# A gated delta-rule attention core between two MoE layers: the head reordered, the next block's products moved by 3, 2, 1 chunks in the first three blocks

## The chip, the cores and the metric

The kernel runs on one core of a Trainium2 chip. The metric is device time in microseconds of one execution, the median of several; smaller is better. The engines are TensorE (PE), VectorE (DVE), ScalarE (ACT), GpSimd (POOL) and the sync engine SP, which here issues DMAs. Each runs its own instruction queue in order, and they meet in semaphores alone.

## The reference

Tokens x are 8 sequences of 512 rows of 128 floats. Three residual parts follow each other; the change touches the second.

```python
x = x + 0.5 * ffn(layernorm(x))      # 8 experts, top 2, capacity 512
x = x + attn(layernorm(x))
x = x + 0.5 * ffn(layernorm(x))

def attn(x):                          # 16 heads of 8
    q = silu(x @ Wq); k = l2_norm(silu(x @ Wk)); v = x @ Wv
    gk = log_sigmoid(x @ Wf1 @ Wf2);  gamma = -sigmoid(x @ Wgamma)
    a = k * gamma[..., None] * exp(gk)
    def step(S, (qt, kt, vt, at, gkt)):
        S = S * exp(gkt)[..., None]
        sab = einsum('bhk,bhkv->bhv', at, S)
        S = S + kt[..., None] * (sab[..., None, :] + vt[..., None, :])
        return S, einsum('bhk,bhkv->bhv', qt, S)
    o = scan(step, 0, ...)            # 512 steps in time
    o = o * sigmoid(x @ Wog1 @ Wog2)
    o = (o - mean(o)) * rsqrt(var(o) + 1e-5) * norm_w
    return o @ Wo
```

## The kernel before, in words

Between the two FFNs stands `attention_core` (L897). It cuts time into 8 blocks (`NBK`) of 64 steps, and a block into 16 chunks (`NCH`) of 4 steps (`C`), for all 8 sequences at once. The recurrence is written in chunks: within a chunk the 4 steps are solved beforehand, so that a chunk needs the state S only three times.

**The recurrence.** For chunk c of block i: VectorE `form_E` (L1626) multiplies Y and the decay with the state; TensorE `add_YS` (L1197) adds the result to a bank that ScalarE has filled with X (`x_to_bank`, L1316, two chunks a bank); VectorE `new_state` (L1645) multiplies the bank by K_bar and reduces it to the next state. `form_E2` (L1635) multiplies the states with Z for the outputs, 4 chunks later (`LAG`), and TensorE's `collect` (L1205) sums them into the bank po, read by `add_O` (L1653).

**The products of block j = i+1** have to be ready by then. GpSimd: `products_a` (k decayed, and a times it: pa), `start_Y` (decays), `products_b` (q times k decayed: pb), `solve_Y`, `outputs` (Z and O; its steps 0, 1, then `gamma_f`, then 2, 3), last `gate_o`. TensorE sums pa over a head in `pa13_pass`, `pa2_pass`, and pb in `pb2_pass`, `pb0_pass`, `pb13_pass`. ScalarE spreads those sums into A and B (`spread_out`, L1309); pb13 uses the bank that B2 is read from, so it waits for B2. VectorE solves X in five or six steps (`solve_X`, L1610) from A and v. ScalarE's `halves` (L1348) copies X out in two halves, which SP stores in DRAM and loads back spread over partitions (`X_spread`), and copies X for GpSimd (`X_copied`). `outputs` waits for X_copied and for B's last part (act2 "pb13").

**The projections of block b = i+2:** k, q, norm, gamma, f passes on TensorE, each followed by a function on ScalarE (Silu, Sqrt, Sigmoid: a change of function may need a table load); `inverse_norms` on VectorE, spread by ScalarE (`inv_spread`, L1411), turned by TensorE (`kinv_pass`), multiplied by VectorE (`make_k`); `v_pass`; and `og_pass` for the gate of block j.

**Rows.** The 4 quarters of the tokens get the last FFN contribution (`add_rank`; quarters 0, 1 on VectorE, 2, 3 on GpSimd), statistics, a scale (`root`, L1327, on ScalarE), are normalised (`normalise`, L1331, 8 activations), transposed by TensorE (`turn`, L1098, one of 8 half quarters) and copied (`columns`, L1342).

**The order** of each engine's queue is written out by hand. All four engines run the same loops, i from -2 to 7 and c from 0 to 15, and within a chunk each has a list of what stands at which c: first the recurrence of block i, then the parts for b and j. On TensorE, pa13 stands at c = 2, pa2 at 3, pb2, pb0, pb13 at 5, 6, 7, gamma at 9, f at 10, kinv at 11 and 12, og at 13, v at 15. On ScalarE, A at 3, K_bar at 5, norm at 6, B2 and B0 at 7, halves and B13 at 8, gamma, f at 9, 10, the spread norms at 11, gate at 13, the first x_to_bank of the next block at 14. On VectorE, solve_X at 5 to 8 and inverse_norms at 7 and 10 come between form_E and new_state of their chunk. Whatever waits in such a place holds up all that stands behind it. In block 7 the same places hold the output's statistics and scales, and GpSimd's `add_attention` adds the projected outputs to x. `keep_clock` (L1230) gives TensorE work in block 7 that nothing uses.

## Time and profile before

| | before |
|---|---|
| median of 3 runs | 819.88 us (818.74 to 820.22) |
| profiled execution, its time | 818.47 us |
| its span | 816.7 us |
| mean granted TensorE clock | 0.885 of full |
| PE busy (share of span) | 577.5 us (71%) |
| VectorE busy | 463.4 us (57%) |
| ScalarE busy | 312.5 us (38%) |
| GpSimd busy | 558.8 us (68%) |

The profile is of one execution, whose time is its span and a further 1.8 us around it. Times in timelines are from the start of the span. A line of a timeline is: start, duration, engine, line of the kernel, operation, output<-input, shapes, count; in brackets the idle time of the engine just before it and what released it. Operations of one group that follow each other are merged in one line with their count, and a duration is then of all of them. Helper lines stand for their callers: L1081 is every matmul of the core by `mm`, L1307 every function. form_E is L1633, new_state L1649 and L1651, form_E2 L1643.

### The profile page before, as it was taken

How to read it: one execution, taken by the hardware profiler on the slowest of the kernel's cores; microseconds unless marked ns; L12 is line 12 of the kernel's file. 1: busy time of each engine (PE TensorE's matmuls, PEld its weight loads, DVE VectorE, ACT ScalarE, POOL GpSimd, SP SyncE). 2: the span in 40 equal slices, each digit the busy share in tenths (PEclk: the TensorE clock that was granted, in tenths of full speed). 3: DMA queues.
4: the chain of work that ended last, by engine and by line, in shares of the span. 5: the costliest groups of instructions: out<-in, count | busy, mean ns of one | idle time of the engine just before them, and what ended most of it. 6: DMA issues, size and time to landing. Idle time of an engine off the chain costs nothing. (4 is left out here: it accounts for less than half of the span.)

```text
span 816.7 us, 9147 instructions
## 1 busy us (share of the span) xinstructions
PE 577.5 (71%) x2735; PEld 405.1 (50%) x2735; DVE 463.4 (57%) x1183; ACT 312.5 (38%) x610; POOL 558.8 (68%) x574
## 2 busy tenths in 40 slices
PE   4606999994476668787787878776790059999950
PEld 3604787773233435454445445554580027777740
DVE  6694212222842587888887888999868512121134
ACT  3512323361357465453645462531150122332620
POOL 1777777456368969798887989845225777776562
PEclk9999999997666699999998999999965569999985
DMA  9923545731404040405040413220121134556517
GB/s 311 405 73 116 167 129 162 209 104 40 101 0 116 0 101 16 116 1 116 1 116 8 109 31 86 53 64 1 28 76 35 51 112 140 155 150 191 147 36 209
DMA packets 79120, 83.35 MB, mean 102 GB/s; under 512 B 7540, under 2 KB 67619, under 8 KB 76000
## 3 DMA queue, kind: packets, MB, share of 16 engines
q1 hardware_dynamic: 70880, 66.49, 29.5%
q0 software_dynamic: 8192, 16.29, 5.9%
q8 instruction: 22, 0.36, 0.2%
q14 instruction: 26, 0.21, 0.1%
HBM read 53.90 MB, written 29.36 MB: 102 GB/s over the span
## 5 line engine op out<-in xcount | busy, mean ns | idle before, releaser
L1081 PE MATMUL att_ps_u<-att_Y_S,constants 128*128 128x256 f32 x256 | 94.4, 452 | 67.1 <-DVE att_Y_S L1633 65.8
L1081 PEld LDWEIGHTS att_ps_u<-att_Y_S,constants 128*128 128x128 f32 x256 | 41.8, 201 | 128.5 <-DVE att_Y_S L1633 125.0
L310 POOL DMA_INDIRECT dispatched_rows<-xnT,second_slot x64 | 62.3, 974 | 40.8 <-DVE second_slot L707 21.6
L319 POOL DMA_INDIRECT expert_outputs<-first_y,first_put_rows x64 | 63.7, 995 | 36.3 <-DVE first_y L807 19.4
L310 POOL DMA_INDIRECT dispatched_rows<-xnT,first_slot x64 | 62.4, 975 | 36.4 <-issue 18.9
L319 POOL DMA_INDIRECT expert_outputs<-second_y,second_put_rows x64 | 63.7, 995 | 32.5 <-issue 17.6
L1649 DVE TENSOR_TENSOR att_Y_S<-att_ps_u,att_K_bar 128x256 f32<-128x256 f32 x128 | 54.1, 422 | 51.2 <-PE att_ps_u L1081 50.5
L586 ACT ACTIVATE second_hT<-second_bank 128x512 f32<-128x512 f32 x64 | 38.2, 597 | 98.7 <-PE second_bank L448 98.7
L1081 PE MATMUL att_ps_o<-att_Z_S,constants 128*128 128x256 f32 x256 | 75.3, 394 | 0.0
L586 ACT ACTIVATE first_hT<-first_bank 128x512 f32<-128x512 f32 x64 | 38.2, 597 | 79.5 <-PE first_bank L448 79.5
L1651 DVE TENSOR_REDUCE att_ps_states<-att_Y_S 128x64 f32<-128x320 f32 x128 | 63.4, 495 | 4.4
L1633 DVE TENSOR_TENSOR att_Y_S<-att_Y_and_decay,att_ps_states 128x320 f32<-128x320 f32 x128 | 62.3, 487 | 5.0
L464 PEld LDWEIGHTS second_bank<-second_w,second_hT 128*128 128x128 f32 x512 | 59.5, 192 | 7.2 <-issue 7.2
L464 PEld LDWEIGHTS first_bank<-first_w,first_hT 128*128 128x128 f32 x512 | 59.5, 192 | 7.2 <-issue 7.2
L807 DVE COPY second_y<-second_bank 128x512 f32<-128x512 f32 x16 | 11.1, 692 | 91.2 <-PE second_bank L464 91.2
L807 DVE COPY first_y<-first_bank 128x512 f32<-128x512 f32 x16 | 11.1, 692 | 90.6 <-PE first_bank L464 90.6
L448 PE MATMUL first_bank<-first_xT,first_w 128*128 128x512 f32 x128 | 59.1, 606 | 2.8 <-issue 2.8
L464 PE MATMUL second_bank<-second_w,second_hT 128*128 128x128 f32 x512 | 59.6, 275 | 0.0
L464 PE MATMUL first_bank<-first_w,first_hT 128*128 128x128 f32 x512 | 59.6, 275 | 0.0
L448 PE MATMUL second_bank<-second_xT,second_w 128*128 128x512 f32 x128 | 58.3, 599 | 0.0
L1325 ACT ACTIVATE att_ps_u<-att_X_spread 128x512 f32<-128x512 f32 x64 | 38.9, 609 | 42.7 <-DVE att_Y_S L1649 42.0
L1081 PEld LDWEIGHTS att_ps_o<-att_Z_S,constants 128*128 128x128 f32 x256 | 50.7, 199 | 7.9 <-DVE att_Z_S L1643 0.2
(320 smaller groups left out, 1248.6 us busy)
## 6 DMA issues: line engine op xcount, KB each, us to landing
att_X_spread<-spread_columns SPq DMA_DIRECT2D x16, 1024.0 KB, 6.9
first_w<-in_L_ffn_w SPq DMA_DIRECT2D x32, 256.0 KB, 3.4
second_w<-in_L_ffn_w SPq DMA_DIRECT2D x32, 256.0 KB, 3.3
xnT<-expert_outputs SPq DMA_DIRECT2D x12, 512.0 KB, 6.9
dispatched_rows<-first_expert_rows SPq DMA_DIRECT2D x4, 1024.0 KB, 8.9
expert_outputs<-first_expert_rows SPq DMA_DIRECT2D x4, 1024.0 KB, 15.2
first_expert_rows<-dispatched_rows SPq DMA_DIRECT2D x16, 256.0 KB, 4.0
second_expert_rows<-dispatched_rows SPq DMA_DIRECT2D x16, 256.0 KB, 4.0
```

The costliest lines, as they stand in the source:

```text
L310: nc.gpsimd.indirect_dma_start(out=g.xe_dram, out_offset=bass.IndirectOffsetOnAxis(ap=R.slot[:, k, t:t + 1], axis=0), in_=xn[:, t, :], in_ ...
L319: nc.gpsimd.indirect_dma_start(out=g.y_dram, out_offset=bass.IndirectOffsetOnAxis(ap=put[:, n:n + 1], axis=0), in_=y[:, u, j, :], in_offse ...
L448: nc.tensor.matmul(ps_h[f][:, :], w1s[:, r % 4, f * P:(f + 1) * P], xT[:, u, :], start=True, stop=True).then_inc(up_done, 1)
L464: ins = nc.tensor.matmul(ps_y[u][:, j * P:(j + 1) * P], hT[:, u, f, j * P:(j + 1) * P], w2s[:, r % 4, f, :], start=(f == 0), stop=(f == NF ...
L586: nc.scalar.activation(hT[:, r % 2, f, :], ps_h[f][:, :], ACT.Gelu_apprx_tanh).then_inc(h_ready, 1)
L807: V.tensor_copy(y[:, r % NY, :, :], ps_y[r % 2][:, :].rearrange("p (j d) -> p j d", j=NJ)).then_inc(y_ready, 1)
L1081: return nc.tensor.matmul(out, w, x, start=start, stop=stop, skip_group_check=not (start and stop))
L1325: nc.scalar.activation(pc[m % 2][:, :, :, :], Xs[:, h, :, :, lo:lo + 2 * C], ACT.Copy).then_inc(x_in, 1)
L1633: V.tensor_tensor(Es[:, :, :, :], chunk(YF[:, i % 2], c, C + 1), states(n, C + 1), ALU.mult).then_inc(E_ready, 1)
L1649: V.tensor_tensor(Es[:, :, :, 0:C], u, chunk(Kbar[:, i % 2], c, C), ALU.mult).then_inc(R_ready, 1)
L1651: V.tensor_reduce(S[:, (n + 1) % SLOTS], Es[:, :, :, :], AX, ALU.add).then_inc(state, 1)
```

## The change

It moves instructions to other places in the queues; no operation of the mathematics changes. `late(i)` is new: 3, 2, 1 for i = 0, 1, 2, else 0. With it:

- TensorE: pa13, pa2, pb2, pb0, pb13 stand at c = 2, 3, 4, 5, 6 plus late(i). open_banks comes before turn(0). In i = -1 the k, q and norm passes of block 1 all come at c = 4, behind pa13 and pa2. turn(4), turn(5) move from i = -1 to i = 0, c = 4 and 7; turn(6), turn(7) from i = 0 to i = 1, c = 10 and 12, into another bank, where turn(6) waits for B of block 2.
- ScalarE: A at 3, K_bar at 5, B2 and B0 at 6, B13 at 7, each plus late(i); halves at 8, in the first three blocks at 10, 9, 9, with the copy of X for GpSimd ahead of the two halves. The end of decay is copied behind B13. q's Silu stands at 1 + late(i). normalise(2) moves to i = 0, c = 1, normalise(3) to i = 1, c = 7, with columns(4) to (7) at their turns. In i = -2, -1 root moves from c = 6, ahead of norm, to c = 8, behind it; for block 0 the norms are spread ahead of f. x_to_bank of the next block's first chunks is at 15 where late(i) > 0.
- GpSimd: products_b comes ahead of start_Y; outputs waits for X_copied only at its second product; add_rank(2) and (3) are gone from it.
- VectorE: add_rank(2) and (3) are done here; solve_X is at 4 to 8, in other steps (shifted by late(i), up to 10); inverse_norms' first part at 9 rather than 7; make_k(1) in block 0, behind form_E of chunk 0. In block 7 output_variance(2) and its scales move two and one chunks later, and the measuring of sums is spread otherwise.

The semaphore counts that go with the moved turns and passes change too (q pass of block 1 waits for A of block 0, pb0 of block 0 for q of block 1). `silu_k`, `silu_q` and `spread_norms` hold what stood in line before.

```diff
+        flat_po = po[:, :, :].rearrange("p b t -> p (b t)")
+        turn_bank = [p1[0], p1[1], p2[0], p2[1], flat_po, flat_po, p2[1], p2[1]]
...
+        def late(i):
+            return {0: 3, 1: 2, 2: 1}.get(i, 0)
...
             def turn(n):
                 pe.wait_ge(rows_ready, n // 2 + 1)
-                if n in (3, 5):
-                    wait(pe, act2, act2_count(0, "pb13") if n == 5 else 0)
-                if n >= 6:
-                    pe.wait_ge(cols_ready, 7 if n == 7 else 5)
+                if n == 6:
+                    pe.wait_ge(act2, act2_count(2, "pb13"))
+                if n in (5, 7):
+                    pe.wait_ge(cols_ready, n)
...
             def pa2_pass(j):
-                if exists(j + 1):
+                if j == 0:
+                    pe.wait_ge(act1, act1_count(0, "f"))
+                elif exists(j + 1):
                     pe.wait_ge(act1, act1_count(j + 1, "q"))
...
+            open_banks()
             turn(0)
             turn(1)
-            open_banks()
...
                         if c == 4:
-                            norm_pass(b, (1, 2))
-                        if c == 5:
+                            if b == 1:
+                                k_pass(b)
+                                q_pass(b)
+                            norm_pass(b, range(4) if b == 1 else (1, 2))
+                        if c == 5 and b != 1:
                             norm_pass(b, (3,))
...
-                            if i == -1:
-                                turn(4)
-                                turn(5)
-                        if i == 0 and c in (10, 12):
+                        if i == 0 and c in (4, 7):
+                            turn(4 if c == 4 else 5)
+                        if i == 1 and c in (10, 12):
                             turn(6 if c == 10 else 7)
...
-                        if c == 2:
+                        if c == 2 + late(i):
                             pa13_pass(j)
-                        if c == 3:
+                        if c == 3 + late(i):
                             pa2_pass(j)
-                        if c == 5:
+                        if c == 4 + late(i):
                             pb2_pass(j)
-                        if c == 6:
+                        if c == 5 + late(i):
                             pb0_pass(j)
-                        if c == 7:
+                        if c == 6 + late(i):
                             pb13_pass(j)
...
+            def silu_k(b):
+                wait(act, k_made, b)
+                function(ACT.Silu, flat(kraw[:, :, :]), p1[0][:, :], b, "k")
+                act.wait_ge(act1, act1_count(b, "k"))
+                nc.scalar.activation(flat(k2[:, :, :]), flat(kraw[:, :, :]), ACT.Square).then_inc(k2_ready, 1)
+
+            def silu_q(b):
+                wait(act, ZO_ready, b - 1)
+                function(ACT.Silu, flat(q[:, b % 2]), p1[1][:, :], b, "q")
...
             def halves(j):
                 act.wait_ge(X_solved, j + 1)
+                wait(act, ZO_ready, j)
+                nc.scalar.activation(flat(X[:, :, :]), p2[0][:, :], ACT.Copy).then_inc(X_copied, 1)
                 for h in range(2):
...
-                wait(act, ZO_ready, j)
-                nc.scalar.activation(flat(X[:, :, :]), p2[0][:, :], ACT.Copy).then_inc(X_copied, 1)
...
-                        elif exists(j):
+                        elif exists(j) and not late(i):
                             x_to_bank(j, 0)
+                    if exists(j) and late(i) and c == 15:
+                        x_to_bank(j, 0)
...
+                        if c == 8 and i < 0:
+                            root(i + 4, slice(8, 16) if i == -2 else slice(16, 32))
...
-                        if c == 12 and i < 0:
-                            normalise(i + 3)
-                            columns(2 * i + 6)
-                            columns(2 * i + 7)
-                        if c == 8 and i == 0:
+                        if c == 12 and i == -2:
+                            normalise(1)
+                            columns(2)
+                            columns(3)
+                        if c == 1 and i == 0:
+                            normalise(2)
+                        if i == 0 and c in (4, 7):
+                            columns(4 if c == 4 else 5)
+                        if c == 7 and i == 1:
                             normalise(3)
-                        if c == 10 and i == 0:
-                            columns(6)
-                        if c == 12 and i == 0:
-                            columns(7)
+                        if i == 1 and c in (10, 12):
+                            columns(6 if c == 10 else 7)
                     if exists(j):
-                        if c == 3:
+                        if c == 3 + late(i):
...
+                            if j == 0:
+                                silu_k(1)
+                                silu_q(1)
...
-                        if c == (7 if j == 0 else 8):
+                        if c == (7 if j == 0 else 8 + (late(i) + 1) // 2):
                             halves(j)
-                        if c == 7:
+                        if c == 6 + late(i):
                             act.wait_ge(pass2, pass2_count(j, "pb2"))
...
-                        if c == 8:
+                        if c == 7 + late(i):
                             act.wait_ge(pass2, pass2_count(j, "pb13"))
...
                 for s in steps:
                     n = C - s
                     for h in range(2):
+                        if (s, h) == (0, 1):
+                            pool.wait_ge(X_copied, j + 1)
...
-            add_rank(2)
-            add_rank(3)
             for i in range(-2, NBK):
                 j, b = i + 1, i + 2
                 if exists(j):
                     products_a(j, j % 2)
+                    products_b(j, j % 2)
                     start_Y(j, j % 2)
-                    products_b(j, j % 2)
                     solve_Y(j, j % 2)
...
+            add_rank(2)
+            wide = {4: ((0, 0),), 5: ((0, 1),), 6: ((1, 0),), 7: ((1, 1),), 8: ((2, 0), (2, 1))}
+            dense = {4: ((0, 0),), 5: ((0, 1),), 6: ((1, 0), (1, 1)), 7: ((2, 0), (2, 1))}
+            X_STEPS = {0: wide, 1: {c + 1: v for c, v in wide.items()}, 2: {c + 2: v for c, v in dense.items()},
+                       3: {c + 3: v for c, v in dense.items()}}
...
-                        if c == 7:
+                        if c == 9:
                             inverse_norms(b, 0)
...
-                        if c == 13:
+                        if c == 13 and b != 1:
                             make_k(b, b % 2)
+                        if c == 0 and b == 2:
+                            make_k(1, 1)
                         if c == 15:
                             if i == -2:
-                                dve.wait_ge(pool_added, 2)
+                                add_rank(3)
                                 statistics(3, (2, 3))
...
-                        if c in (6, 7):
-                            output_variance(2, 3, c - 6)
-                        if c in (9, 10):
-                            output_scales(2, 2, 3, c - 9)
-                        if c >= 9:
-                            measure_sums(0 if c < 13 else 1, range(2 * (c - 9), 2 * (c - 8)) if c < 13 else range(2 * (c - 13), 2 * (c - 12)))
+                        if c in (8, 9):
+                            output_variance(2, 3, c - 8)
+                        if c in (10, 11):
+                            output_scales(2, 2, 3, c - 10)
+                        if c in (6, 7, 12, 13):
+                            m = (6, 7, 12, 13).index(c)
+                            measure_sums(0, range(2 * m, 2 * m + 2))
+                        if c >= 14:
+                            measure_sums(1, range(2 * (c - 14), 2 * (c - 13)))
...
-            measure_sums(1, (6, 7))
+            measure_sums(1, range(4, NB))
             measure_sums(2, range(NB))
```

## Rows read from the trace of the kernel before

**Rows 1.** Timeline of VectorE, one undisturbed chunk (start us, us, engine, line).

```profile
308.28 0.49 DVE L1633 TENSOR_TENSOR att_Y_S<-att_Y_and_decay,att_ps_states 128x320 f32<-128x320 f32 x1
...
309.56 0.42 DVE L1649 TENSOR_TENSOR att_Y_S<-att_ps_u,att_K_bar 128x256 f32<-128x256 f32 x1 [0.46 <-PE att_ps_u L1081]
...
310.55 0.49 DVE L1633 TENSOR_TENSOR att_Y_S<-att_Y_and_decay,att_ps_states 128x320 f32<-128x320 f32 x1
```

**Rows 2.** Stretches by block: busy PE, PEld, DVE, ACT, POOL; PEclk, DMA share, GB/s.

```profile
259.60:308.30 48.70, 34.52 (x104) 20.80 (x104) 29.71 (x71) 27.73 (x54) 40.16 (x43) 0.79 0.29 70
308.30:348.60 40.30, 31.12 (x107) 20.05 (x106) 31.77 (x74) 19.42 (x35) 35.33 (x38) 0.92 0.25 60
348.60:387.00 38.40, 30.19 (x108) 18.86 (x106) 31.98 (x75) 19.47 (x35) 34.06 (x37) 0.96 0.27 62
387.00:424.30 37.30, 28.66 (x107) 17.93 (x106) 31.93 (x74) 19.47 (x35) 32.93 (x36) 1.00 0.27 64
424.30:464.50 40.20, 31.27 (x107) 20.05 (x106) 31.78 (x74) 19.41 (x35) 35.16 (x38) 0.92 0.25 59
...
502.90:540.70 37.80, 29.42 (x114) 19.88 (x112) 33.58 (x88) 14.35 (x33) 33.02 (x36) 1.00 0.26 63
540.70:588.90 48.20, 33.58 (x134) 24.88 (x134) 43.69 (x134) 7.05 (x14) 14.19 (x8) 0.96 0.00 1
```

**Rows 3.** Timeline of the head, up to the first new_state.

```profile
215.10 2.18 DVE L1664 SCALAR_TENSOR_TENSOR x_tokens<-gated_outputs,rank_weight,x_tokens 128x128 f32<-128x128 f32 x8
...
219.57 2.22 DVE L1804 TENSOR_TENSOR att_stat_work<-att_stat_work 128x8 f32<-128x8 f32 x1
...
226.12 0.21 ACT L1329 ACTIVATE att_stat_work<-att_stat_work 128x8 f32<-128x8 f32 x1 [2.21 <-DVE att_stat_work L1807]
...
249.24 0.66 ACT L1353 ACTIVATE att_X_halves<-att_ps_stage 128x256 f32<-128x256 f32 x2 [0.90 <-DVE att_ps_stage L1623]
...
265.35 1.11 ACT L1325 ACTIVATE att_ps_u<-att_X_spread 128x512 f32<-128x512 f32 x2
...
267.27 0.42 DVE L1649 TENSOR_TENSOR att_Y_S<-att_ps_u,att_K_bar 128x256 f32<-128x256 f32 x1 [7.18 <-PE att_ps_u L1081]
```

**Rows 4.** Timeline of GpSimd and of TensorE's pa13, blocks 0 and 1.

```profile
268.82 1.28 POOL L1475 TENSOR_TENSOR att_a<-att_k,att_sig_gamma 128x512 f32<-128x512 f32 x1
...
275.00 2.05 PE L1081 MATMUL att_ps_stage<-att_a_k,constants 128*128 128x384 f32 x4 [3.23 <-POOL att_a_k L1484]
...
295.21 1.27 POOL L1531 TENSOR_TENSOR att_ZO<-att_Y_and_decay,att_B 128x512 f32<-128x512 f32 x1 [6.82 <-ACT att_B L1314]
...
309.86 1.27 POOL L1475 TENSOR_TENSOR att_a<-att_k,att_sig_gamma 128x512 f32<-128x512 f32 x1
...
316.06 1.11 PE L1081 MATMUL att_ps_stage<-att_a_k,constants 128*128 128x384 f32 x4 [1.57 <-POOL att_a_k L1484]
```

**Rows 5.** Timeline of single steps in blocks 0 and 3.

```profile
280.58 0.89 ACT L1439 ACTIVATE att_K_bar<-att_k_decayed 128x128 f32<-128x128 f32 x3
...
289.92 3.17 ACT L1338 ACTIVATE att_normalised<-x_tokens,att_stat_work 128x128 f32<-128x128 f32 x8
...
299.10 0.68 PE L1081 MATMUL att_ps_stage<-constants,att_inverse_norms 128*128 128x128 f32 x4 [1.06 <-ACT att_inverse_norms L1411]
...
402.09 0.62 ACT L1314 ACTIVATE att_B<-att_ps_stage 128x256 f32<-128x256 f32 x1
...
404.36 1.03 PE L1081 MATMUL att_ps_stage<-att_q_k,constants 128*128 128x384 f32 x4
...
409.83 1.27 POOL L1531 TENSOR_TENSOR att_ZO<-att_Y_and_decay,att_B 128x512 f32<-128x512 f32 x1 [2.96 <-ACT att_B L1314]
...
410.87 1.28 ACT L1307 ACT_TABLE_LOAD   x1 [1.35 <-PE att_ps_stage L1081]
```

**Rows 6.** Timeline of VectorE in block 7 and in the tail.

```profile
556.44 1.87 DVE L1802 TENSOR_TENSOR output_scales<-output_statistics 128x8 f32<-128x8 f32 x1
...
586.92 0.69 DVE L1655 TENSOR_TENSOR gated_outputs<-att_ps_o,att_ZO 128x512 f32<-128x512 f32 x1 [0.69 <-PE att_ps_o L1081]
```

More of the change, by code:

```diff
@@ L1325, in x_to_bank, with spread_norms @@
                 nc.scalar.activation(pc[m % 2][:, :, :, :], Xs[:, h, :, :, lo:lo + 2 * C], ACT.Copy).then_inc(x_in, 1)
+            def silu_k(b):
[6 more added lines that the diff above has]
+                function(ACT.Silu, flat(q[:, b % 2]), p1[1][:, :], b, "q")
+            def spread_norms(b):
+                act.wait_ge(inv_ready, b + 1)
+                if b:
+                    act.wait_ge(pass1, pass1_count(b - 1, "kinv"))
+                src = norm[:, :, :].rearrange("p n (h o) -> p (n h) o", o=1).broadcast_to([P, 4 * H, HD])
+                nc.scalar.activation(inv[:, :, :].rearrange("p n (h k) -> p (n h) k", k=HD), src, ACT.Copy).then_inc(inv_spread, 1)
             def root(n, s):
@@ L1432, in _ @@
                             spread_out(A, p1[1], 0, 2, -1.0).then_inc(act2, 1)
-                        if c == 4:
-                            act.wait_ge(decay_done, j + 1)
-                            nc.scalar.activation(YF[:, j % 2, :, C:C + 1], decay[:, j % 2, :, C - 1:C], ACT.Copy).then_inc(end_decay_ready, 1)
-                        if c == 5:
+                            if j == 0:
+                                silu_k(1)
+                                silu_q(1)
+                        if c == 5 + late(i):
                             for s in range(C):
@@ L1460, in _ @@
                         output_root(1, slice(0, 2 * NB))
-                    if i == NBK - 1 and c == 7:
+                    if i == NBK - 1 and c == 9:
                         output_root(2, slice(2 * NB, 3 * NB))
@@ L1522, in outputs @@
                     pool.wait_ge(Y_solved, j + 1)
-                    pool.wait_ge(X_copied, j + 1)
                     pool.wait_ge(act2, act2_count(j, "pb13"))
@@ L1547, in gate_o @@
                 G.tensor_tensor(out, out, gate[:, i % 3].rearrange("p (b n) t -> p b (n t)", b=NB), ALU.mult).then_inc(o_ready, 1)
-            def add_rank(q):
-                pool.wait_ge(g.last_rows[q], 16)
-                rows = by_time(g.projected, q)
-                w = g.weight[:, 1, :].rearrange("p (b q o) -> p b q o", q=4, o=1)[:, :, q].broadcast_to([P, NB, D])
-                G.tensor_tensor(rows, rows, w, ALU.mult).then_inc(rank_step, 1)
-                pool.wait_ge(rank_step, q - 1)
-                G.tensor_tensor(by_time(g.x, q), by_time(g.x, q), rows, ALU.add).then_inc(pool_added, 1)
             def add_attention(q):
@@ L1744, in _ @@
                     if exists(j):
-                        for s, part in {5: ((0, 0),), 6: ((0, 1),), 7: ((1, 0), (1, 1)), 8: ((2, 0), (2, 1))}.get(c, ()):
+                        for s, part in X_STEPS[late(i)].get(c, ()):
                             solve_X(j, j % 2, s, part)
                     if exists(b):
-                        if c == 7:
+                        if c == 9:
                             inverse_norms(b, 0)
```

48 lines of the change are left out of this document (18 added, 30 removed).

## The prediction, made blind

> **What bounds it now.** I read the page for the shape, then the timeline around one chunk, then the stretches block by block, then the timeline of the places where a chunk is late. The attention core is one recurrence of 128 chunks, each needing the state of the one before. An undisturbed chunk is in [rows 1]: form_E at 308.28 on VectorE, TensorE's product, new_state from 309.56, the next form_E at 310.55. That is 2.27 us, so a block of 16 chunks costs 36.3 us at least. The bound is this loop through two engines, each of which waits for the other; work beside it is free only while it fits the gaps. The core ends when the last chunk ends, and the second FFN follows it, so a microsecond here is one of the kernel.
>
> [rows 2] give the blocks: from form_E of block 0 to that of block 1 48.7 us, then 40.3, 38.4, 37.3, 40.2, 37.8 for block 6, and 48.2 for block 7 with the tail (block 5 has block 2's 38.4). Some 40 us are above 36.3 a block. I look for who releases the late chunks.
>
> - **Head.** The first new_state starts at 267.27, though form_E ran at 259.62 with VectorE idle 7.18 before it [rows 3]. X was in the bank only after 265.35, because ScalarE's queue held normalise(2) and columns 4, 5 first. Earlier, GpSimd's add_rank and VectorE's small operations collide: L1804, eight elements wide, takes 2.22 us, so root(2) comes at 226.12, and the first norm stands right behind it in ScalarE's queue.
> - **Block 0, chunk 3; block 1, chunk 3.** TensorE waits in its queue at pa13 for GpSimd's pa: idle 3.23 before 275.00 and 1.57 before 316.06 [rows 4]. GpSimd is late because it starts products_a(1) at 268.82 and products_a(2) at 309.86, after the ZO of the block before.
> - **GpSimd** works 33 to 35 us of each of blocks 1 to 6 [rows 2] and waits for B: 6.82 before 295.21, 2.96 before 409.83 [rows 4, 5].
> - **TensorE's clock.** pa13 took 2.05 at 275.00 and 1.11 at 316.06: half and full clock. [rows 2] show 0.79 granted over block 0, 0.92 over blocks 1 and 4, 1.00 over block 3. The blocks that hold a wait are those with the low clock, so a stall costs more than itself; block 4 has one at chunk 3 like block 1's and loses about 1.6 us again in chunks at a low clock.
>
> **The change, part by part.**
>
> *Head.* Removed from ScalarE ahead of the first X: normalise(2) (eight activations, as the 3.17 of [rows 5]) and columns 4, 5 (512 columns each: about 0.6, half of the 1.11 of [rows 3]); from TensorE turn(4), turn(5). root(2) now follows norm(0), so norm(0) waits for TensorE alone: it comes near 223.7 rather than 226.2, and with spread_norms ahead of f, products_a(0) starts 3.5 earlier. add_rank(2), (3) go to VectorE, 2.2 each, under waits. Against it: k(1), q(1) passes, both silus and Kbar now stand ahead of B(0), so halves(0) comes near 249.0 to 250.8 (before 249.24). ScalarE's queue from B13(0) runs: table load 1.28, norm 0.2, root, gamma pass 1.0 to 2.1, table load 1.28, gamma, f, spread, decay (2.3), kinv and og 2.1 to 3.6, gate and x_to_bank 1.2. With B13 done at 247.4 to 252.2, new_state(0) starts at 258 (full clock throughout) to 265.3 (half throughout). The head before was mostly at half, so I take 263.6: **-3.7** (bounds -9, -2). products_a(1) gains 2.4 (bounds 1 to 4).
>
> VectorE's add_rank(3) reads two operands in SBUF while GpSimd multiplies. The row at 219.57 shows 2.22 for eight elements in that case [rows 3], so I count its eight operations as up to one GpSimd op (0.7 to 1.3) late each; X(0) then still ends before ScalarE can copy it. The Trainium skill, SBUF — State Buffer, section on the two separate sides, has such a VectorE op and GpSimd block each other for a whole instruction; the trace agrees. It would hold GpSimd back too, by up to eight of VectorE's 0.27 us.
>
> *Block 0, products slid by 3.* pa13 at chunk 5: GpSimd is ready (266.4 + 6.2 = 272.6, chunk 5 at 274). The stall at chunk 3 (3.9 with its slow pa13) goes, and three slow chunks. **Next late:** pb13 now stands at chunk 9 of TensorE's queue and needs B2, which ScalarE does after gamma(2) of the same chunk. From form_E of chunk 9: add_YS and the gamma pass (about pb13's 1.03) 2.1, load 1.28, gamma 0.6, B2 0.62, pb13 1.03 [rows 5] = 5.7, against 2.8 when the next add_YS is due: **3.0**. Behind it: f, X copy, halves, B13, all before spread_norms, at 11.2 where kinv, in TensorE's queue ahead of chunk 12's add_YS, wants it by 9.8: **1.5**. The row of 299.10 shows kinv waiting 1.06 for it already, just hidden. Small ones 0.3, slow chunks 2.0. From new_state(0) to block 1: 35.0 + 6.8 = 41.8, before 308.3 - 267.3 = 41.0: **+0.8**.
>
> *Block 1, slid by 2, with normalise(3).* GpSimd starts products_a(2) 14.65 (309.86 - 295.21) after B13(1), some 4 us into the block; slid by two chunks (4.5) this doesn't stall. ScalarE from A's end at 14.8: x_to_bank 0.6, load and norm 1.5, normalise(3) 3.17, Kbar 1.35 (its first three copies are 0.89 in [rows 5]), x_to_bank 0.6, B2 0.6 = 22.7. TensorE's pb13 (chunk 8) waits for it; add_YS is due at 21.3, gets away at 23.8: **2.5**. Then gamma (pass, load, 0.6), X copy, halves, B13 end at 30.1; turn(6) at chunk 10 waits for B13 with the add_YS of chunk 11 behind it, due 28.4: **2.5**. Kinv 0.5, small 0.3, slow chunks 2.0: 44.1 against 40.3: **+3.8**.
>
> *Block 2, by 1.* Products_a(3) start 3.3 in: 0.75 at chunk 4, 0.5 at chunk 5 (X waits for A), 0.9 small, 1.2 slow: 39.7 against 38.4: **+1.3**. halves(3) stands behind gamma(4) at chunk 9, so X is copied 5.2 after form_E of chunk 9, and GpSimd, now done early with B, waits for it.
>
> *Block 3, by 0.* That puts products_a(4) 5.2 + 14.6 - 16.9 = 2.9 in, and TensorE allows 0.3: **2.5** at chunk 3. pb13 at chunk 6: form_E of chunk 6 is at 387.0 + 6 x 2.27 = 400.6 and B2 starts at 402.09 [rows 5], because x_to_bank, a load and norm stand ahead. pb13 ends 3.3 after form_E with add_YS due at 2.8: **0.5**, in each block from here. Gone is 0.7 at chunk 7, where two solve steps and the norm shared VectorE's gap. With 0.4 small and 1.2 slow: 40.9 against 37.3: **+3.6**.
>
> *Blocks 4 to 6.* B13 now comes before GpSimd asks: its wait of 2.96 goes, it needs 35.5 a block and runs ahead, no stall at chunk 3. 36.3 + 0.5 + 0.3 + 0.7 slow = 37.8, 37.8, 37.2: **-2.4, -0.6, -0.6**.
>
> *Block 7.* output_variance(2) leaves chunk 6, where L1802 takes 1.87 against GpSimd's add [rows 6]; measure_sums takes its place, waits 0.3 to 0.5 for x_added. Chunks 7 to 10 lose 0.3 each less: **-2.7**. Four bn_stats more (0.4) in the tail are covered by the 0.69 that VectorE idles before add_O [rows 6]; without it they cost 0.4. X_copied waited for later, products_b ahead of Y, and open_banks ahead of turn(0) cost nothing: GpSimd does the same work, and TensorE only waits for rows before turn(0), which VectorE makes; were open_banks late, turn(0) would start later by as much.
>
> Sum: -3.7 + 0.8 + 3.8 + 1.3 + 3.6 - 2.4 - 0.6 - 0.6 - 2.7 = **-0.5**. Against the profiled execution (818.47, its span 816.7) 818.0; the median is 1.4 above it, so 819.4.
>
> A page's price, apart from this: the Trainium skill, ScalarE: Activation LUTs, "What ACT_TABLE_LOAD costs", counts a drain beside the load, 2.66 us in all. By it each serial switch (three in the head, one each in the stalls of blocks 0 and 1) would be 1.4 longer, and the time some 5 us later. The row at 410.87 has 1.28, and its next row here, B2 at 402.09, has no idle time in front of it though a load and the norm precede it [rows 5]; so the sum keeps 1.28.
>
> **Rivals.**
> 1. *The clock stays high.* In the head, where the low clock makes up most of 265.3 - 258, and in blocks 0 and 1 (4 us of slow chunks, passes at twice their length). For it: the wait at chunk 3 that preceded the half-clock stretch is gone. Against: I find new waits of 2.5 to 3. It gives -4 in the head and -4 in blocks 0 to 3, and short stalls overlapping: about 810. Chance 0.33.
> 2. *Slower: each new wait drags the clock.* Place: TensorE's queue at pb13 of chunk 9 in block 0 and chunk 8 in block 1. It decides once gamma's pass runs at half clock (2.1 for 1.0), since pass, load, B2, pb13 are in series: 2 us more at each of the four long stalls, less the overlap. 819.4 + 7 = 826. For it: pa13 at 2.05. Chance 0.27.
> 3. *It doesn't slide the bound.* If GpSimd's ZO sets the pace, slides only move the wait: block 1 to 3 stay as now, head -2.4, blocks 4 to 7 as above: 815. Chance 0.05, inside the first's range.
> 4. My forecast, 816 to 823: 0.35.
>
> **Numbers.** 819.4. A measurement tells about 0.2% (1.6 us) from no change. Of my forecast's 0.35, 0.09 is faster, 0.17 same, 0.09 slower. Rivals 1 and 3 add 0.38 to faster, rival 2 adds 0.27 to slower: 0.47, 0.17, 0.36. The range goes from 808 (rival 1) to 829 (rival 2, with the bounds of the head).
>
> **To check.** first new_state at 258 to 265; no wait for GpSimd at pa13 in block 0; TensorE idle at pb13 of chunk 9, block 0, released by ScalarE's B; normalise(3) ahead of B2 in block 1; a wait for GpSimd at chunk 3 of block 3; blocks 4 to 6 under 38; no B wait on GpSimd from block 3. I am wrong if block 1 takes under 41 or the head gains over 7.

## The result, and the profile after

The changed kernel took 815.86 us (median of 6 runs, 814.28 to 816.79), the kernel before 820.01 beside it (818.74 to 820.51): ratio 0.9951, 95% interval 0.9938 to 0.9964, faster by 0.5%. I had forecast 819.4 with a range of 808 to 829. The profiled execution took 816.49 (span 814.7), so the two profiles differ by 2.0, the medians by 4.15. The rest lies in which executions were profiled: the one of before (818.47) was 1.5 under its median and shorter than all of its six, that of the changed kernel 0.6 over its own.

The stretches of the changed kernel, form_E to form_E, columns as in [rows 2]; the last ends with the second FFN's first product:

```profile
254.80:305.00 50.20, 36.17 (x104) 23.07 (x104) 30.72 (x72) 25.39 (x50) 40.15 (x43) 0.76 0.29 67
305.00:346.30 41.30, 30.24 (x115) 19.62 (x114) 31.57 (x74) 23.02 (x45) 31.87 (x34) 0.96 0.22 53
346.30:386.90 40.60, 29.74 (x107) 18.79 (x106) 31.57 (x74) 19.32 (x36) 35.20 (x39) 0.96 0.20 46
386.90:429.60 42.70, 32.32 (x108) 20.27 (x106) 31.86 (x75) 19.15 (x35) 38.49 (x40) 0.88 0.33 76
429.60:466.40 36.80, 28.65 (x108) 17.61 (x106) 31.75 (x75) 19.20 (x35) 34.18 (x37) 1.00 0.27 65
466.40:504.30 37.90, 30.07 (x108) 18.54 (x106) 31.82 (x75) 19.20 (x35) 35.27 (x38) 0.95 0.27 63
504.30:541.70 37.40, 28.96 (x114) 19.78 (x112) 33.55 (x87) 14.21 (x32) 30.75 (x34) 1.00 0.27 64
541.70:587.00 45.30, 32.22 (x135) 24.09 (x135) 41.24 (x135) 7.08 (x15) 13.93 (x7) 1.00 0.00 1
```

The first four blocks are longer than in [rows 2], the last four shorter. Term by term, from the timelines (in brackets the difference to before, taken ahead of rounding):

| term | before | forecast | after |
|---|---|---|---|
| first new_state | 267.27 | -3.7 | 260.72 (-6.55) |
| from it to block 1 | 41.0 | +0.8 | 44.2 (+3.2) |
| block 1 | 40.3 | +3.8 | 41.4 (+1.0) |
| block 2 | 38.4 | +1.3 | 40.6 (+2.2) |
| block 3 | 37.3 | +3.6 | 42.7 (+5.35) |
| blocks 4, 5, 6 | 116.4 | -3.6 | 112.1 (-4.2) |
| block 7 and tail | 48.3 | -2.7 | 45.2 (-3.0) |

The timeline at the late chunks (head, block 0, block 1, block 3), to be read beside [rows 3] and [rows 4]:

```profile
229.67 6.40 DVE L1676 SCALAR_TENSOR_TENSOR x_tokens<-gated_outputs,rank_weight,x_tokens 128x128 f32<-128x128 f32 x8
...
260.72 0.42 DVE L1661 TENSOR_TENSOR att_Y_S<-att_ps_u,att_K_bar 128x256 f32<-128x256 f32 x1 [2.62 <-PE att_ps_u L1083]
...
283.50 1.28 ACT L1315 ACT_TABLE_LOAD   x1 [2.82 <-PE att_ps_stage L1083]
...
285.94 2.08 PE L1083 MATMUL att_ps_stage<-att_q_k,constants 128*128 128x384 f32 x4 [2.52 <-ACT att_B L1322]
...
292.64 1.28 POOL L1556 TENSOR_TENSOR att_ZO<-att_Y_and_decay,att_B 128x512 f32<-128x512 f32 x1 [8.33 <-ACT att_B L1322]
...
293.32 1.19 PE L1083 MATMUL att_ps_stage<-constants,att_inverse_norms 128*128 128x128 f32 x4 [2.19 <-ACT att_inverse_norms L1350]
...
328.05 1.13 PE L1083 MATMUL att_ps_stage<-att_q_k,constants 128*128 128x384 f32 x4 [1.69 <-ACT att_B L1322]
...
334.98 0.63 PE L1108 MATMUL att_ps_stage<-constants,att_normalised 128*128 128x128 f32 x4 [1.81 <-ACT att_B L1322]
335.00 1.28 POOL L1556 TENSOR_TENSOR att_ZO<-att_Y_and_decay,att_B 128x512 f32<-128x512 f32 x1 [7.33 <-ACT att_B L1322]
...
390.32 1.26 POOL L1499 TENSOR_TENSOR att_a<-att_k,att_sig_gamma 128x512 f32<-128x512 f32 x1
...
396.49 2.04 PE L1083 MATMUL att_ps_stage<-att_a_k,constants 128*128 128x384 f32 x4 [3.38 <-POOL att_a_k L1508]
```

Chunk 3 of block 0 no longer waits for GpSimd. In its place stand the forecast waits: pb13 for B at 285.94, behind gamma's table load; kinv for the norms at 293.32; pb13 and turn(6) for B in block 1; and pa13 for GpSimd in block 3. What the forecast did not look at in blocks 0 and 1 is GpSimd's own wait for B. It was 6.82 in block 0 before [rows 4] and 3.48 in block 1, whose row is this; now it is 8.33 and 7.33.

```profile
332.98 1.27 POOL L1531 TENSOR_TENSOR att_ZO<-att_Y_and_decay,att_B 128x512 f32<-128x512 f32 x1 [3.48 <-ACT att_B L1314]
```

### The profile page after: what moved, and what is told of

It is laid out like the page before. It is cut to its first block and busy times, and to the rows that moved or that the text cites. A ratio compares the mean times of both kernels' runs of the same rounds, so it can differ in the third digit from the quotient of the medians.

```text
span 814.7 us, 9150 instructions
## 1 busy us (share of the span) xinstructions
PE 577.6 (71%) x2735; PEld 404.7 (50%) x2735; DVE 466.5 (57%) x1199; ACT 310.9 (38%) x610; POOL 550.5 (68%) x570
```

## The experiments

Theory 1: a chunk is late where a product or copy stands behind another block's work in a queue written by hand, and a slide adds to that. Theory 2: GpSimd's chain sets the pace, and slides only move its stall. Theory 3: TensorE's clock makes most of the loss. All runs are in one table; each ratio is to runs of the kernel before made beside it. "Stretch" is from the first new_state to form_E of block 4 in the one profiled execution, before 157.0. What a chunk "loses" is its time over the 2.27 of an undisturbed one. The edits are shortened: names stand for the lines that they call.

| kernel | median us (range, runs) | ratio to before, 95% | first new_state | stretch |
|---|---|---|---|---|
| changed | 815.86 (814.28 to 816.79, 6) | 0.9951, 0.9938 to 0.9964 | 260.7 | 168.9 |
| e1_b_first | 813.90 (808.37 to 815.36, 7) | 0.9938, 0.9922 to 0.9954 | 260.1 | 162.2 |
| e2_rows_block3 | 814.24 (811.24 to 815.78, 6) | 0.9944, 0.9927 to 0.9961 | 259.8 | 164.1 |
| e3_halves_first | 812.16 (811.19 to 814.53, 6) | 0.9921, 0.9902 to 0.9940 | 260.4 | 163.7 |
| e4_slide_4 | 816.33 (814.14 to 819.37, 12) | 0.9969, 0.9954 to 0.9984 | 259.8 | 163.3 |
| e5_no_slide | 802.87 (802.41 to 805.77, 5) | 0.9799, 0.9780 to 0.9818 | 260.8 | 154.3 |
| e6_block7_old | 819.87 (818.86 to 822.40, 12) | 1.0002, 0.9990 to 1.0013 | 261.0 | 168.9 |
| e7_rows2_head | 821.53 (816.91 to 823.10, 12) | 1.0015, 1.0001 to 1.0028 | 265.6 | 170.7 |
| e8_rank_gpsimd | 818.44 (816.20 to 821.87, 12) | 0.9990, 0.9975 to 1.0004 | 261.2 | 168.3 |
| e9_slide_2_order | 800.99 (798.47 to 803.64, 5) | 0.9776, 0.9755 to 0.9797 | 260.3 | 151.3 |
| e10_clock_kept | 801.11 (798.90 to 801.49, 5) | 0.9769, 0.9753 to 0.9785 | 260.6 | 152.3 |
| e11_slide_2_clock | 797.73 (796.42 to 802.22, 5) | 0.9753, 0.9731 to 0.9775 | 261.1 | 149.4 |
| e12_slide_3_clock | 801.27 (800.90 to 801.45, 5) | 0.9779, 0.9765 to 0.9792 | 260.2 | 154.7 |

### One wait at a time

**e1_b_first.**

```diff
@@ ScalarE, block 0, chunk 9
+if c == 9 and i == 0: B2, B0
 if c == 9: gamma
-if c == 6 + late(i): B2, B0
+if c == 6 + late(i) and i != 0: B2, B0
```

> One edit to the changed kernel: in block 0 ScalarE spreads B2 and B0 ahead of gamma of chunk 9, not behind it. Theory 1 (each late chunk is one item late in a hand-written queue): TensorE's pb13 no longer waits for gamma's pass, table load and function, so the late chunk 9 of block 0 (3.58 over 2.27) goes to under 0.5, the wait for kinv two chunks on (1.96) stays, and the kernel is 3 us faster (2.5 to 4.5, with a slow-clock chunk or two saved). Theory 2 (GpSimd's chain of ZO sets the pace): block 0 gets shorter, but block 1 waits for GpSimd's pa instead, and under 1 us is left. Theory 3 (the clock makes the loss): the wait goes, and the slow chunks stay; about 2 us faster.

Chunk 10 of block 0 loses 0.5 where it lost 3.58 in the changed kernel, and chunk 12 0.39 for 1.96; from the first new_state to block 1 it takes 38.1 for 44.2. GpSimd starts with B at 288.46 after 3.89 idle, for 8.33. So the wait was where the forecast put it. The profiled execution, at 808.37, was the fastest of the seven by 4.8; the median gains only some 1 to 2 on the changed kernel, under theory 1's 2.5, and the intervals overlap. So the place of the wait is shown, its price in the time is not. Blocks 2 and 3 still lose 3.33 and 4.43 at one chunk each.

**e2_rows_block3.**

```diff
-ScalarE: if c == 7 and i == 1: normalise(3)
+ScalarE: if c == 12 and i == 3: normalise(3)
-TensorE, ScalarE: if i == 1 and c in (10, 12): turn, columns(6, 7)
+TensorE, ScalarE: if i == 3 and c in (14, 15): turn, columns(6, 7)
```

> The last quarter of the rows (normalise, turns and columns 6 and 7) moves from block 1, chunks 7 to 12, to block 3, chunks 12 to 15. Theory 1: block 1 loses its waits at pb13 (1.17 with its slow chunks) and at the turn behind B (1.89), and goes from 41.4 to 37.5 to 38.5; block 3 has room for the rows behind kinv and gains at most 0.7; kernel 2.5 to 4 us faster. Theory 2 (GpSimd's pace): block 2 waits longer at pa13 for what block 1 gained, under 1 us in all.

Chunks 9 and 11 of block 1 lose 0.18 and nothing, where they lost 1.17 and 1.89; but B now comes all behind gamma at once and kinv waits for the norms behind it, 2.19 at chunk 12. The two stalls became one: block 1 takes 40.6 for 41.4, where theory 1 had 37.5 to 38.5. Block 3 carries normalise(3) and both turns without a late chunk behind them. The time can't be told from the changed kernel's, so theory 1 missed there too.

**e3_halves_first.**

```diff
+if c == 9 and i == 2: halves(j)
 if c == 9: gamma
```

> In block 2 ScalarE copies X (halves) ahead of gamma of chunk 9. Theory 1: GpSimd no longer waits 3.84 for X, products_a(4) starts 3 to 3.8 earlier, and the wait at chunk 3 of block 3 (4.43, with 1.5 of slow chunks behind it) falls to 0.3 to 1.3; kernel 3.5 to 5.5 us faster. Theory 3 (the clock is low there for other reasons): the wait falls by 3.8 at most and the slow chunks stay, 3 to 3.5 faster. Theory 2: GpSimd is then the bound from block 3 on, block 4 gets a wait of its own.

ScalarE had been idle for 2.12 when X was solved, and gamma's product ended a microsecond later still. X is copied at 371.17 rather than behind gamma, GpSimd's wait for it is 0.92 for 3.84, and products_a(4) starts 0.5 into block 3 instead of 3.4. The largest stall of the changed kernel (4.43) is down to 0.24, and the ratio is 0.003 lower (the intervals just touch). It isn't all gain: blocks 3, 4 and 5 now lose 1.1, 1.1 and 0.9 at chunks 9 and 10, which e10_clock_kept is about, while block 4 of the changed kernel lost nothing there and block 5 1.0 at chunk 14. The rows of X and of pa13:

```profile
371.17 0.60 ACT L1376 ACTIVATE att_X<-att_ps_stage 128x512 f32<-128x512 f32 x1 [2.12 <-DVE att_ps_stage L1638]
...
371.85 1.27 POOL L1559 TENSOR_TENSOR att_ZO<-att_X,att_B 128x512 f32<-128x512 f32 x1 [0.92 <-ACT att_X L1376]
...
386.46 1.27 POOL L1502 TENSOR_TENSOR att_a<-att_k,att_sig_gamma 128x512 f32<-128x512 f32 x1
...
392.67 1.10 PE L1083 MATMUL att_ps_stage<-att_a_k,constants 128*128 128x384 f32 x4 [0.54 <-POOL att_a_k L1511]
```

**e4_slide_4.**

```diff
-return {0: 3, 1: 2, 2: 1}.get(i, 0)
+return {0: 3, 1: 2, 2: 1, 3: 1}.get(i, 0)
```

> Block 3 slides by one chunk too (3, 2, 1, 1). If the lateness of products_a(4) comes from X being copied behind gamma wherever the slide is 1, as I hold, then the wait at pa13 in block 3 falls from 4.4 to about 2, but GpSimd waits for X again in block 3 and block 4 gets a wait of about 3 at chunk 3: within 1 us of the changed kernel. If the slide only ended one block too early, block 3 loses its wait and none comes back: 3 to 4 us faster.

As the first expectation had it, with a loss of 0.82 for the 2 in block 3 and 4.45 for the 3 in block 4, and a time 0.5 from the changed kernel's. Block 3 falls from 42.7 to 37.8, block 4 rises from 36.8 to 42.7, with the same row one block on:

```profile
426.52 1.27 POOL L1499 TENSOR_TENSOR att_a<-att_k,att_sig_gamma 128x512 f32<-128x512 f32 x1
...
432.69 2.04 PE L1083 MATMUL att_ps_stage<-att_a_k,constants 128*128 128x384 f32 x4 [3.39 <-POOL att_a_k L1508]
```

The stall belongs to the first block whose slide is smaller than the one before it. This run also shows how far two executions of the same instructions go apart: up to block 2 this kernel is the changed kernel. Here the first new_state came at 259.78, block 1 at 301.68 and block 2 at 344.73, against 260.72, 304.96 and 346.33. pb13 of block 0 took 1.13 here, at full clock, and 2.08 there; pb13 of block 1 took 1.75 here and 1.13 there. So block 0 took 41.9 here and block 1 43.05, against 44.2 and 41.4: of the 2.3 that the one took less, the other took 1.7 more.

**e5_no_slide.**

```diff
-return {0: 3, 1: 2, 2: 1}.get(i, 0)
+return {}.get(i, 0)
```

> Edit: late(i) is 0 in every block, all else as in the changed kernel (head, norms, block 7). Slid, the stretch from the first new_state to block 4 took 168.9 us in the changed kernel's profile; before it took 157.1 with one stall at chunk 3 in blocks 0 and 1. Theory 1 (a stall comes where a product or copy stands behind another block's work in a hand-written queue; each slid chunk makes B late and the slides cost more than they save): the stalls at pb13 of blocks 0 and 1 go; chunk 3 of block 0 waits for GpSimd some 5 (products_a(1) starts 4.0 after the first new_state, before it was 1.5), blocks 1 and 2 some 2 each, GpSimd waits for B under 3 where it waited 8.3 and 7.3. The stretch takes 159 to 163, the time 806 to 811. Theory 2 (GpSimd's own work sets the pace of the first blocks and slides only move the wait): the stretch stays at 166 to 170, time 814 to 818. Theory 3 (clock): the long wait at chunk 3 of block 0 lowers the clock for a long stretch after it, 170 or more, time above 818.

13 us faster than the changed kernel, more than theory 1 said; theory 2 had the stretch unchanged and theory 3 had it longer, so neither tells what the slid blocks lose. One stall is left, 6.28 at chunk 3 of block 0; then blocks 1 to 4 take 36.8, 37.9, 37.7 and 37.6.

```profile
264.82 1.27 POOL L1499 TENSOR_TENSOR att_a<-att_k,att_sig_gamma 128x512 f32<-128x512 f32 x1
...
270.98 2.04 PE L1083 MATMUL att_ps_stage<-att_a_k,constants 128*128 128x384 f32 x4 [5.65 <-POOL att_a_k L1508]
...
300.21 1.28 POOL L1499 TENSOR_TENSOR att_a<-att_k,att_sig_gamma 128x512 f32<-128x512 f32 x1
...
323.48 1.27 POOL L1556 TENSOR_TENSOR att_ZO<-att_Y_and_decay,att_B 128x512 f32<-128x512 f32 x1 [3.64 <-ACT att_B L1322]
```

GpSimd has B of block 1 20.7 after the block's start (323.48 - 302.79), where the changed kernel had it after 30.0 (335.00 - 304.96); in both, products_a of the next block starts 15.9 after that. The two slid chunks are 4.5 of the 9.3. Most of the rest, going by the rows, is gamma's gate and the copies of X, which stand ahead of B's last part in the changed kernel (330.99 to 333.78) and behind it here, and what chunks 5, 6 and 9 lose (2.8). It is not normalise(3): that stands ahead of B's last part here too (319.23 to 322.37), and without it in block 1 e2_rows_block3 still had B only after 28.9.

### The parts that were forecast to gain

**e6_block7_old.**

```diff
@@ VectorE, block 7
-output_variance(2) at chunks 8, 9; sums at 6, 7, 12 to 15
+output_variance(2) at chunks 6, 7; sums from 9, as before
```

> Edit: only the last block's VectorE order is put back as before (output_variance(2) in chunks 6 and 7, measure_sums(0) from chunk 9). Theory 1 (the gain of block 7 is its own, as forecast: VectorE's small operations beside GpSimd's add): from the start of block 7 to the second FFN 48.0 (45.2 in the changed kernel, 48.3 before), time 818 to 819. Rival (block 7 gained from GpSimd being ahead): 45 to 46, time unchanged at 816.

Block 7 to the second FFN takes 48.3 (590.28 - 542.01), as before; the row of 1.87 is back at 557.76 and chunks 7 to 9 lose 0.5 each. The gain is the order's own. The time is 4.0 over the changed kernel's (by the ratios 0.5%, 4.2), a little over theory 1's mark.

**e7_rows2_head.**

```diff
@@ i = -1: normalise(2), columns and turns 4, 5 ahead of the first X
+if c == 12 and i == -1: normalise(2); columns(4); columns(5)
-if c == 1 and i == 0: normalise(2); turns and columns at 4, 7
```

> Edit: normalise(2), columns 4 and 5 and turns 4 and 5 are put back ahead of the first X, as before. Theory 1: ScalarE's queue ahead of the first X is longer by 3.2 + 1.2: the first new_state comes at 264.5 to 266 (260.7 in the changed kernel); block 0 loses its 0.5 at chunks 4 and 5 and some of chunk 6, so from new_state to block 1 it takes 42.5 to 43.5; time 818 to 820. Rival (GpSimd's chain sets the pace: products_a(1) starts at 264.7 all the same and the stalls of blocks 0 to 2 shrink by what the start is later): time 815 to 817.

First new_state at 265.61, inside theory 1's bounds, 4.9 later than in the changed kernel. The time went up by 5.7, above its mark: block 0 did not get shorter, since A of block 1 came late behind the same queue (GpSimd idle 5.28 for it at 282.88). The rival, a fixed GpSimd chain that absorbs a late start, is out for the head.

**e8_rank_gpsimd.**

```diff
@@ add_rank(2), add_rank(3)
-VectorE: scalar_tensor_tensor, 8 operations each
+GpSimd: tensor_tensor mult, tensor_tensor add
```

> Edit: add_rank(2) and add_rank(3) back on GpSimd (two operations each of about 1.3), VectorE waits for them; the rest as in the changed kernel. Theory 1 (VectorE doing them costs it 2.2 and, beside GpSimd, up to 6.4, but takes GpSimd's 5 us out of the way of products_a(0)): products_a(0) and with it B13(0) come 2 to 4 later, first new_state 262.5 to 264.5, time 817 to 819. Rival (the 6.4 of the eight operations at 229.67 holds GpSimd's a, k inverse and k just as long, so where the rank is added makes no difference): first new_state at 260 to 261.5, time 815 to 816.5.

In the profile GpSimd does the four operations at 218.07 to 226.7 and starts a at 231.49 for 230.12; the first new_state is at 261.18, inside the rival's bounds. The time, 818.44, is theory 1's. The profiled execution was the fastest of the twelve and cannot show where the rest lies. That the rank on VectorE gains is shown by the time alone (2.6 between the two medians; the ratios, 0.9990 and 0.9951, have intervals apart); how it gains is open.

### What is left when B comes on time

**e9_slide_2_order.**

```diff
+return {0: 2}.get(i, 0)
@@ ScalarE, block 0, chunk 9
+if c == 9 and i == 0: B13; halves(j)
 if c == 9: gamma
```

> Edit: slides of 0 but in the first block, where it is 2; there B13 and the copies of X stand ahead of gamma(2) in ScalarE's queue. Without slides the profile has one stall, 6.28 at chunk 3 of block 0, and products_a(2) starts at 300.2, 2.6 ahead of block 1. Theory 1 (a slide is worth what it uncovers, 2.27 a chunk, as long as B and X aren't held behind the next block's gate): the stall is 6.28 - 4.54 = 1.7 at chunk 5, products_a(2) starts within 1 of 300.2, block 1 has no stall over 1.5; stretch from the first new_state to block 4 150 to 153 (154.3 without slides, 168.9 changed kernel), time 798 to 801. Theory 2 (GpSimd's chain sets the pace, the slide moves the stall into block 1): block 1 has a stall of 3 to 5 at chunk 3, time 802 to 804, as without slides or worse. Theory 3 (the long stall pays for itself in clock or the slide costs as such): over 804.

As theory 1 had it: 1.89 at chunk 5 of block 0, products_a(2) at 299.45, no stall in block 1 (36.8), stretch 151.3. The stretch shows the gain over no slide (3.0); the times are 1.9 apart and their intervals overlap.

**e10_clock_kept.**

```diff
+if 0 < i < NBK - 1 and c in (7, 8):
+    pe.wait_ge(act2, act2_count(j, "pb0"))
+    mm(p1[1][:, 0:256], hs, g.c("collect")[:, 0:256])
```

> Edit: slides of 0 everywhere, and in blocks 1 to 6 TensorE multiplies 256 columns of constants (result unused) at chunks 7 and 8, where its queue holds nothing but the recurrence. Without it, blocks 2 to 4 each lose 0.5 at chunks 9 and 10 while TensorE's granted clock is 0.64 (362 to 365), after 3 us in which it worked 1.77. Theory 1 (those chunks are lost to the clock alone): blocks 2 to 4 come down from 37.7 to 36.8 and the 1.07 at chunk 14 of block 5 may go too; the time is 799.5 to 801, against 802.9 without. Rival A (VectorE's norm beside GpSimd's add, 0.62 for 0.18, delays the chunk and the product): no change, 802 to 804. Rival B (the added product stands in the way of the recurrence): each of 12 chunks loses up to 0.3, 804 to 807.

Stretches in block 2 of e5_no_slide:

```profile
359.00:362.00 3.00, 1.77 (x6) 1.16 (x6) 2.57 (x7) 1.15 (x3) 2.92 (x4) 0.79 0.12 44
362.00:365.00 3.00, 3.00 (x9) 1.78 (x8) 2.27 (x6) 0.46 (x1) 2.92 (x3) 0.64 0.57 147
```

and of e10_clock_kept:

```profile
359.00:362.00 3.00, 2.21 (x10) 1.43 (x8) 2.90 (x8) 1.15 (x3) 3.00 (x3) 1.00 0.13 44
362.00:365.00 3.00, 2.58 (x8) 1.06 (x6) 2.90 (x7) 2.32 (x4) 2.92 (x3) 1.00 0.62 175
```

Blocks 1 to 5 take 36.8 each, to 0.03. The twelve added products cost nothing that shows. Without them the granted clock falls from its upper level (2.4 GHz) to its lower one (1.2 GHz) in the chunk where TensorE's queue holds only the recurrence: it is 0.79 and 0.64 in the mean of the two stretches, and the next two chunks lose 0.5 each. That is theory 3 in its own place, a microsecond a block and not the cause of the slid blocks' loss. The profiled execution is 3.8 shorter than e5_no_slide's, the median only 1.8, a little over theory 1's mark, and the intervals overlap: two of the five executions took 798.9 at a mean clock of 0.906, the other three 801.1 to 801.5 at 0.902, and where those three lose is not known.

**e11_slide_2_clock.**

```diff
+both edits: e9_slide_2_order and e10_clock_kept
```

> Edit: the slide of 2 in the first block with B13 and X ahead of gamma(2), and the extra product at chunks 7 and 8 of blocks 1 to 6, together. Theory 1 (the two gains are independent: block 0 shorter by its own, blocks 2 to 5 at 36.8 by the clock): from the first new_state to block 4 149.2 to 150 (38.96 + 3 x 36.8 = 149.4; 151.3 with the slide alone, 152.3 with the product alone), the time 797 to 799 (both alone gave 801.0). Rival (they share a gain: GpSimd, further ahead, waits and gives it back): 800 to 801.

The stretch is 149.4, the sum of the parts, and 797.73 is the lowest median here: 2.5% under before. It is 3.3 under those of the two parts, though the intervals of the ratios overlap a little.

**e12_slide_3_clock.**

```diff
-return {0: 2}.get(i, 0)
+return {0: 3}.get(i, 0)
@@ ScalarE, block 0: B2, B0, gamma, B13, X, f, norms, halves
```

> Edit: as the run before, but a slide of 3 in the first block, as the changed kernel has there; B2 and B0 ahead of gamma(2), B13 and X behind it and ahead of f(2), the halves last. Theory 1 (a slide past what it has to uncover, 6.28 / 2.27 = 2.8 chunks, still costs nothing if B isn't held): block 0 loses its last 1.9 at chunk 5, B13 comes 1 to 1.5 later than with a slide of 2, products_a(2) starts at 300.5 to 301.5 against a block 1 that begins at 298, so its pa13 may be 0 to 1 late: the stretch to block 4 takes 148.5 to 150, the time 796.5 to 799. Rival (GpSimd's chain from products_a(1) at 264.7 through B13 to products_a(2) sets the pace of the first two blocks): block 1 gets a stall of 2 to 3 at chunk 3, the stretch takes 151 to 152.5, the time 799.5 to 802.

The rival, and a longer stretch than it had: from the first new_state to block 1 it gains 1.3 on the run before (37.7 for 39.0), and block 1 loses 2.70 at chunk 3 and 1.7 at the next two, 4.3 more in all. B comes at 286.26, products_a(2) 14.6 later at 300.90, which is 3.0 into block 1. Blocks 2 and 3 lose another 1.1 each, at chunks 13 and 14: the granted clock was 0.66 and 0.77 from 369 to 375 in spite of the added products, which stand at chunks 7 and 8.

```profile
300.90 1.27 POOL L1526 TENSOR_TENSOR att_a<-att_k,att_sig_gamma 128x512 f32<-128x512 f32 x1
...
307.08 1.10 PE L1083 MATMUL att_ps_stage<-att_a_k,constants 128*128 128x384 f32 x4 [3.00 <-POOL att_a_k L1535]
```

One rule fits the chunks at which pa13 waits for GpSimd, from block 1 on: a block slid by s may have products_a start 0.3 + 2.27 s after its own start, and what it is later is lost. The 0.3 is read from these rows. Where pa13 runs at half clock, 0.9 to 1.4 more is lost.

| kernel, block | products_a into the block | slide | by the rule | lost |
|---|---|---|---|---|
| e12_slide_3_clock, 1 | 3.03 | 0 | 2.7 | 2.70 |
| e2_rows_block3, 3 | 3.42 | 0 | 3.1 | 3.09 |
| e4_slide_4, 3 | 3.40 | 1 | 0.8 | 0.82 |
| e3_halves_first, 3 | 0.53 | 0 | 0.2 | 0.24 |
| e9_slide_2_order, 1 | 0.20 | 0 | none | none |
| changed kernel, 3 (half clock) | 3.41 | 0 | 3.1 | 4.43 |
| changed kernel, 2 (half clock) | 4.55 | 1 | 2.0 | 3.14 |

## Why the prediction was right, and where it was not

The time lay in the range, 3.5 under the number, with the sign to which I gave most. That it came so near is in good part luck. Against the profile, the head, block 1 and blocks 4 to 7 came 6.5 lower than forecast, and blocks 0, 2 and 3 came 5.1 higher; the other 2 of the 3.5 come from which executions were profiled. Neither of my two signs of being wrong came, but both were near: block 1 took 41.4 for the 41, the head gained 6.55 for the 7.

- **Head, -3.7.** Right in mechanism: e7_rows2_head gives back 4.9 by putting the same work ahead of X. Mis-sized by 2.9: k and q passes, norm and pb2 ran at full clock (the two products of q's pass took 1.12, at half they take 2.07), where the step was "The head before was mostly at half, so I take 263.6"; B13 was done by 248.3, near the lower end of 247.4 to 252.2. That is rival 1, the clock that stays high, for the part of the head up to B13; behind it gamma's and f's passes (2.08 and 1.91) still ran at half. VectorE's eight operations took 6.40 for 2.18 beside GpSimd, and GpSimd's own a 1.39 for 1.26. The Trainium skill, SBUF — State Buffer, "SBUF: two separate sides", says that a VectorE operation with two inputs in SBUF and a GpSimd operation that reads SBUF need the same pair of ports, and that whichever starts first holds it for its whole instruction. The trace agrees: seven of the eight operations end some 0.15 behind the end of a GpSimd operation (231.66 behind 231.51, 232.76 behind 232.60), and most of the loss is VectorE's.
- **Block 0, +0.8.** Both waits are there; +3.2 in the profiled execution, +0.9 in e4_slide_4's with the same code. The half-clock pb13 between them is my rival 2 at one of its four places, though the sign that I gave for it, gamma's pass at half clock, was not there (1.02 at 282.40). It did not decide the time: at the long waits of block 1 no product ran at half clock in this execution (pb13 1.13, kinv 0.68). In e4_slide_4's it was the other way round, block 0 at full clock and pb13 of block 1 at 1.75.
- **Block 1, +3.8.** Measured +1.0 (+2.7 in e4_slide_4). The marks of the chain were right: pb13 had B2 23.1 into the block for my 22.7, and B's last part was ready at 30.0 for my 30.1 (A ended 15.9 in for my 14.8, and ScalarE's chain from there took 7.2 for 7.9). The step that failed is the 2.0 for slow chunks, which I added on top of the waits. They were 1.6, at chunks 5 and 6, ahead of the wait for B2, and so ran in time in which TensorE would have waited anyway: chunk 9 lost 1.17 for my 2.5, chunk 11 1.89 for 2.5.
- **Blocks 2 and 3, +1.3 and +3.6.** The step that failed is "Products_a(3) start 3.3 in": they started 4.55 in. It follows from block 1: B came when forecast, products_a 15.9 behind it, but the block was 41.4 long and not 44.1 (30.0 + 15.9 - 41.4 = 4.5). How the 3.3 came about the prediction does not show; its own marks give 1.9 (30.1 + 15.9 - 44.1). Block 3's 2.9 was 3.4. Both stalls were of the kind forecast and larger, 3.14 for 0.75 and 4.43 for 2.5, pa13 at half clock for a part.
- **Blocks 4 to 7, -3.6 and -2.7.** -4.2 and -3.0, confirmed for block 7 by e6_block7_old. But the reason for blocks 4 to 6 was not the slides: e5_no_slide has no pa13 stall from block 1 on. GpSimd's wait for B went to 0.08 in blocks 4 and 5, as forecast; 1.12 and 1.48 of it were left in blocks 3 and 6.
- **Rival 3** (0.05) came nearest to the cause. It had "slides only move the wait"; it did not see that without them there would be next to none. I priced each slide by the stall that it took away in its own block, and never asked what the same change without it would do. With GpSimd's products_b ahead of Y, B's products and copies a chunk earlier than before and X's wait later, the unslid kernel takes 154.3 for the stretch; the slides bring it to 168.9. Which of these three parts took away the stalls of before was not tested.
- **The table load** of 1.28 was right: it starts at 283.50 and gamma stands right behind it at 284.79. By the 2.66 of the Trainium skill, ScalarE: Activation LUTs, "What ACT_TABLE_LOAD costs", the first pb13 would by my estimate have been 1.4 later; no row here shows that drain. (Five switches at 1.4 would also be 7, where I wrote some 5.)

## What to carry to other kernels

When producer and consumer go round in a ring over blocks, delaying the consumer's turn in one block delays what it hands back, so a slide that shrinks from block to block pays back at each step what it gained. It is free only as far as the next block's products would have been early: here by 2.6, and ahead of an unslid block a slide of two cost nothing (e9_slide_2_order) and one of three cost that block 4.3 (e12_slide_3_clock). Compute the deadline on the ring (here products_a, 15.9 behind B, may start 0.3 into the next block, so B must be there 36.8 + 0.3 - 15.9 = 21.2 after the block's start; without slides it came at 20.7, slid by two at 30.0), then look at each queue for what stands ahead of that hand-over, before moving any consumer. A large change is best tested by taking out the part with the most forecast costs first: that alone was worth 13 us.

## What I had not expected of the hardware

- In blocks without any stall the clock fell in one chunk and was back two chunks later: TensorE worked 1.77 of the 3 us from 359 to 362, the granted clock fell in that stretch (0.79) and was 0.64 in the next. With 0.4 more work there it stayed at 1.00 (e10_clock_kept). The work of one stretch alone does not tell: from 368 to 371 e5_no_slide has the same 1.77 at 1.00.
- The same instructions can run at either clock: blocks 0 and 1 took 44.2 and 41.4 in the changed kernel's profile, 41.9 and 43.05 in e4_slide_4's, with pb13 of block 0 at 2.08 and 1.13. Both pairs came again, the first in e6_block7_old, the second in e3_halves_first. These profiles came from different jobs, and whether it goes by the chip or by the moment stays open. Profiles of one execution say little about a change of 2 us.
- VectorE's scalar_tensor_tensor on two operands in SBUF took 0.80 for 0.27 an operation (6.40 and 2.18 for eight) while GpSimd worked, and seven of the eight ended 0.15 behind an operation of GpSimd.
